# Reordering the first loads, and the waits on them, in an eight-core stack of four layers

### What is the reference?

```python
def _L0_attn_ref(x, W_qkv, W_out):
    qkv = x @ W_qkv.T                      # x is (8, 1024, 128), 16 heads of 8
    qkv = qkv.reshape(Bx, Tx, 3 * nH, Hs).transpose(0, 2, 1, 3)
    q, k, v = (qkv[:, :nH], qkv[:, nH:2 * nH], qkv[:, 2 * nH:])
    q = jax.nn.softmax(q, axis=-1) * Hs ** (-0.5)
    k_exp = jnp.exp(k - jnp.max(k, axis=2, keepdims=True))
    k_exp_cumsum = jnp.cumsum(k_exp, axis=2)
    kv_outer = jnp.einsum('bhtc,bhtd->bhtcd', k_exp, v)
    kv_cumsum = jnp.cumsum(kv_outer, axis=2)
    kv = kv_cumsum / (k_exp_cumsum[..., None] + 1e-09)
    xo = jnp.einsum('bhtc,bhtcd->bhtd', q, kv)
    return xo.transpose(0, 2, 1, 3).reshape(Bx, Tx, Dm) @ W_out.T
x = _layernorm(x + _L0_attn_ref(x, L0_attn_W_qkv, L0_attn_W_out))
x = _layernorm(x + _L0_ffn_ref(x, ...))
x = _layernorm(x + _L1_attn_ref(x, ...))
x = _layernorm(x + _L1_ffn_ref(x, ...))
```

### What does the change do?

SyncE issues the keys, then shape_c, the own tokens and w_moe; the foreign tokens, sel, b2 and w_l1 are issued behind the second set of keys. GpSimd sets its three constants first, and issues its five small tables when the first keys are in. ScalarE loads w_attn in two pieces, q and k first, the rest (v, out, gate) with a semaphore of its own. TensorE waits for shape_c at the first turning of exponents, for the second piece of w_attn at the first values, and loads its registers from place ahead of the first turning of the sums; VectorE loads its register behind its first queries. The first keep_clock has 6 matmuls where it had 7. Semaphores of the small tables are counted anew.

```diff
--- before.py
+++ after.py
@@ -475,14 +475,19 @@
         def _(sp):
 
             sp.dma_start(xT[0][:], io["keys_x"][0]).then_inc(s("x_in"), 16)
+            sp.dma_start(shape_c[:], io["shape_c"]).then_inc(s("const_in"), 16)
             sp.dma_start(x1[:, 0:T], io["token_x"][:, 0:T]).then_inc(s("own_in"), 16)
             sp.dma_start(w_moe, io["w_moe"].rearrange("p (b n) -> p b n", n=P)).then_inc(s("moe_w_in"), 16)
-            sp.dma_start(x1[:, T:], io["token_x"][:, T:]).then_inc(s("foreign_in"), 16)
-            sp.dma_start(w_l1[:], io["w_l1"]).then_inc(s("l1_w_in"), 16)
             for b in range(1, B):
 
                 sp.wait_ge(s("v_ps"), b + 1)
                 sp.dma_start(xT[0][:], io["keys_x"][b]).then_inc(s("x_in"), 16)
+                if b == 1:
+
+                    sp.dma_start(x1[:, T:], io["token_x"][:, T:]).then_inc(s("foreign_in"), 16)
+                    sp.dma_start(sel_raw[0:PARTS * KP, :], io["sel"]).then_inc(s("spread_in"), 16)
+                    sp.dma_start(b2_raw[0:PARTS * KP, :], io["b2"]).then_inc(s("spread_in"), 16)
+                    sp.dma_start(w_l1[:], io["w_l1"]).then_inc(s("l1_w_in"), 16)
 
             sp.wait_ge(s("window_ps"), 2 * (CH * (NF - 2) + 2))
             sp.dma_start(tern_w[:], io["tern_w"].rearrange("p (b n) -> p b n", n=P)).then_inc(s("tern_in"), 16)
@@ -495,14 +500,14 @@
         @block.gpsimd
         def _(pool):
             pl = nc.gpsimd
-            pl.dma_start(place[:], io["place"]).then_inc(s("place_in"), 16)
-            for dst, src in ((rank[:], io["rank"]), (bias_row[:], io["bias_row"]),
-                             (vec[:], io["vec"]), (ssm_w[:], io["ssm_w"]), (b2_raw[0:PARTS * KP, :], io["b2"]),
-                             (sel_raw[0:PARTS * KP, :], io["sel"])):
-                pl.dma_start(dst, src).then_inc(s("small_in"), 16)
             pl.memset(eps_c[:], EPS).then_inc(s("filled"), 1)
             pl.memset(one_c[:], 1.0).then_inc(s("filled"), 1)
             pl.memset(eps_in[:], EPS_IN).then_inc(s("filled"), 1)
+
+            pool.wait_ge(s("x_in"), 16)
+            pl.dma_start(place[:], io["place"]).then_inc(s("place_in"), 16)
+            for dst, src in ((rank[:], io["rank"]), (bias_row[:], io["bias_row"]), (vec[:], io["vec"]), (ssm_w[:], io["ssm_w"])):
+                pl.dma_start(dst, src).then_inc(s("small_in"), 16)
 
             steps = [0]
 
@@ -671,8 +676,8 @@
         @block.scalar
         def _(act):
             a = nc.scalar
-            act.dma_start(w_attn[:], io["w_attn"]).then_inc(s("attn_w_in"), 16)
-            act.dma_start(shape_c[:], io["shape_c"]).then_inc(s("const_in"), 16)
+            act.dma_start(w_attn[:, 0:2 * P], io["w_attn"][:, 0:2 * P]).then_inc(s("attn_w_in"), 16)
+            act.dma_start(w_attn[:, 2 * P:], io["w_attn"][:, 2 * P:]).then_inc(s("value_w_in"), 16)
             a.preload_act_table_set(LN_EXP)
             act.wait_ge(s("filled"), 3)
 
@@ -832,7 +837,7 @@
                     query_log(t + 1)
                 if t == 1:
                     weights_high(2)
-                    act.wait_ge(s("small_in"), 16 * 6)
+                    act.wait_ge(s("spread_in"), 16 * 2)
                     a.activation(sel[:].rearrange("p u n -> p (u n)"), sel_raw[0:PARTS * KP, :], ACT.Copy).then_inc(s("sel_done"), 1)
                 if ahead and t >= NO:
                     evac_kexp(t + 2, (0,))
@@ -856,7 +861,7 @@
                 if t == 2:
 
                     act.wait_ge(s("const_in"), 16)
-                    act.wait_ge(s("small_in"), 16 * 6)
+                    act.wait_ge(s("small_in"), 16 * 4)
                     a.activation(cmat_r[:], cmat, ACT.Copy)
                     a.activation(a_exp[:], a_log, ACT.Exp).then_inc(s("decay_step"), 1)
                     act.wait_ge(s("decay_step"), 1)
@@ -1108,6 +1113,8 @@
                 b = batch_of(t)
                 pe.wait_ge(s("kexpT_done"), b + 1)
                 ge(pe, s("val_done"), t)
+                if t == 0:
+                    pe.wait_ge(s("value_w_in"), 16)
                 for i, half in enumerate(key_parts(t)):
                     for c in range(CH):
                         at = half * TILE + c * P
@@ -1133,6 +1140,7 @@
             def turn_kexp(t, parts=(0, 1)):
                 b = batch_of(t)
                 if t == 0:
+                    pe.wait_ge(s("const_in"), 16)
                     pe.wait_ge(s("qsh_done"), 1)
                 ge(pe, s("zs_done"), t)
                 pe.wait_ge(s("kexpT_done"), b + 1)
@@ -1288,19 +1296,18 @@
                         t_.then_inc(s("gateT_ps"), 1)
 
 
-            keep_clock(7, 0)
+            keep_clock(6, 0)
             pe.wait_ge(s("attn_w_in"), 16)
-            pe.wait_ge(s("const_in"), 16)
             all_keys(0)
             queries(0)
             keep_clock(3, 0)
-            pe.wait_ge(s("place_in"), 16)
-            first_at = [pe.value_load(first_of[0:1, j:j + 1].bitcast(I32), min_val=0, max_val=(B - 1) * J) for j in range(B)]
             values(0)
             turn_kexp(0)
             keep_clock(1, 0)
             values(1)
             keep_clock(1, 0)
+            pe.wait_ge(s("place_in"), 16)
+            first_at = [pe.value_load(first_of[0:1, j:j + 1].bitcast(I32), min_val=0, max_val=(B - 1) * J) for j in range(B)]
             turn_sums(0)
             turn_kexp(1)
             for t in range(NF):
@@ -1413,7 +1420,7 @@
                 if spare:
                     pe.wait_ge(s("moe_done"), spare_tile(unit) + 1)
                 if what == "bias":
-                    pe.wait_ge(s("small_in"), 16 * 6)
+                    pe.wait_ge(s("small_in"), 16 * 4)
                     pe.wait_ge(s("l1_w_in"), 16)
                     for j in range(2):
                         mm(bank[:, 5, j:j + 1], in_w[:, j * P:(j + 1) * P], vcol("lns_b"), start=True, stop=True)
@@ -1711,7 +1718,7 @@
 
             def centre_out_weights():
 
-                dve.wait_ge(s("attn_w_in"), 16)
+                dve.wait_ge(s("value_w_in"), 16)
                 link(v_.reduce_sum(wmean[:, 0:1], wout_raw, axis=AX))
                 link(v_.tensor_scalar(wmean[:, 1:2], wmean[:, 0:1], -1.0 / P, None, ALU.mult))
                 v_.tensor_scalar(wout[:], wout_raw, wmean[:, 1:2], None, ALU.add).then_inc(s("wout_done"), 1)
@@ -1727,7 +1734,7 @@
             def mean_down_bias():
 
                 rows = slice(0, PARTS * KP)
-                dve.wait_ge(s("small_in"), 16 * 6)
+                dve.wait_ge(s("spread_in"), 16 * 2)
                 link(v_.reduce_sum(wmean[rows, 50:51], b2_raw[rows, :], axis=AX))
                 v_.tensor_scalar(wmean[rows, 51:52], wmean[rows, 50:51], -1.0 / P, None, ALU.mult).then_inc(s("b2_mean"), 1)
 
@@ -1831,14 +1838,14 @@
 
             v_.memset(zeros[:], 0.0).then_inc(s("zeros_done"), 1)
             dve.wait_ge(s("filled"), 3)
-            dve.wait_ge(s("place_in"), 16)
-            own_from = dve.value_load(mine[0:1, 0:1].bitcast(I32), min_val=0, max_val=BLOCK - 1)
             key_max(0)
             query_shift(0)
             key_sums(0)
             query_sum(0)
             denominator(0)
             query_less(0)
+            dve.wait_ge(s("place_in"), 16)
+            own_from = dve.value_load(mine[0:1, 0:1].bitcast(I32), min_val=0, max_val=BLOCK - 1)
             centre_out_weights()
             for t in range(NF):
                 more = t + 1 < NF
```

### What did one profiled run look like?

One profiled execution on the slowest core, in us unless ns is written; L12 is line 12 of the kernel. 1 busy time (PEld: TensorE's weight loads), 2 busy tenths in 40 slices (PEclk: granted clock), 3 DMA queues, 4 the chain that ended last, 5 costly groups with the idle time before them and its releaser, 6 DMA issues.

```text
span 555.2 us, 6729 instructions; the slowest of 8 cores (547.5 to 555.2 us)
## 1 busy us (share of the span) xinstructions
PE 491.4 (88%) x2064; PEld 323.9 (58%) x2064; DVE 412.1 (74%) x612; ACT 257.3 (46%) x426; POOL 348.1 (63%) x327
## 2 busy tenths in 40 slices
PE   3767767999999999694999999998999979988796
PEld 2535433655556564243776777776776557656575
DVE  0489997798888988666589868676666788887434
ACT  0233533434425442213544556554556634435996
POOL 3149855999999999930346675868584636564100
PEclk8799888999999999997799999999999999999899
DMA  8701000101101000000000000000000000000001
GB/s 210 254 27 38 9 30 1 38 1 39 38 1 38 0 1 18 21 0 1 0 1 1 1 1 2 1 1 0 2 2 0 1 1 2 0 1 2 0 1 38
DMA packets 3074, 11.42 MB, mean 21 GB/s; under 512 B 416, under 2 KB 1008, under 8 KB 2784
## 3 DMA queue, kind: packets, MB, share of 16 engines
q1 hardware_dynamic: 2448, 9.84, 5.6%
q10 hardware_dynamic: 288, 0.66, 0.5%
q0 software_dynamic: 304, 0.50, 0.4%
HBM read 10.47 MB, written 0.52 MB: 20 GB/s over the span
## 4 chain that ended last, share of the span: by engine, by line
PE 62%; DVE 20%; issue 6%; ACT 5%; POOL 3%; DMA 3%; DVEq 0%; ACTq 0%; POOLq 0%
PE bank L1188 10%; PE bank L1347 8%; PE bank L1349 7%; PE bank L1348 7%; PE bank L1209 6%; DMA shape_c<-in_shape_c 3%; PE bank L1378 2%; PE bank L1114 2%; PE bank L1099 2%; DVE work L1922 2%; DVE work L1914 2%; PE bank L1270 1%; PE bank L1557 1%; PE bank L1249 1%; DVE work L1629 1%
## 5 line engine op out<-in xcount | busy, mean ns | idle before, releaser
L641 POOL TENSOR_TENSOR h_lo<-work,h_hi 128x512 fp32r<-128x512 f32 x81 | 105.7, 1308 | 112.6 <-ACT h_hi L877 103.1
L962 ACT ACTIVATE work<-bank,vec 128x512 f32<-128x512 f32 x81 | 55.7, 687 | 84.8 <-PE bank L1349 81.5
L1914 DVE SCALAR_TENSOR_TENSOR work<-bank,vec,work 128x512 f32<-128x512 f32 x72 | 54.0, 750 | 35.5 <-ACT work L962 28.0
L1347 PE MATMUL bank<-t_hi,w_lo 128*128 128x512 f32 x162 | 78.5, 485 | 0.0
L526 POOL TENSOR_TENSOR work<-work 128x1024 f32<-128x1024 f32 x23 | 61.4, 2688 | 15.9 <-ACT work L709 9.5
L1349 PE MATMUL bank<-t_hi,w_hi 128*128 128x512 f32 x162 | 65.4, 404 | 0.0
L1348 PE MATMUL bank<-t_lo,w_hi 128*128 128x512 f32 x162 | 65.3, 403 | 0.0
L1922 DVE TENSOR_TENSOR work<-work,bank 128x512 f32<-128x512 f32 x72 | 49.5, 687 | 16.0 <-PE bank L1378 13.0
L877 ACT ACTIVATE h_hi<-work 128x512 fp32r<-128x512 f32 x81 | 50.6, 625 | 19.2 <-DVE work L1922 12.7
L526 POOL TENSOR_TENSOR x<-work 128x1024 f32<-128x1024 f32 x26 | 51.7, 1988 | 1.4 <-POOL b_part L550 0.3
L1696 DVE TENSOR_TENSOR work<-bank,work 128x512 f32<-128x512 f32 x36 | 24.3, 688 | 18.3 <-PE bank L1188 11.9
(11 more groups left out here) (326 smaller groups left out, 1088.7 us busy)
## 6 DMA issues: line engine op xcount, KB each, us to landing
xT<-in_keys_x SPq DMA_DIRECT2D x8, 512.0 KB, 3.5
x<-in_token_x SPq DMA_DIRECT2D x1, 1792.0 KB, 24.5
x<-in_w_moe SPq DMA_DIRECT2D x1, 1728.0 KB, 19.6
x<-in_token_x SPq DMA_DIRECT2D x1, 512.0 KB, 11.5
tern_w<-in_tern_w SPq DMA_DIRECT2D x1, 512.0 KB, 3.3
out<-work SPq DMA_DIRECT2D x4, 128.0 KB, 1.9
w_l<-in_w_l SPq DMA_DIRECT2D x1, 458.0 KB, 24.3
shape_c<-in_shape_c ACTq DMA_DIRECT2D x1, 384.0 KB, 14.8
```

Source lines behind the costliest of these rows:

```text
L641: pl.tensor_tensor(h_lo[v % DEEP][:], hid[v % DEEP], h_hi[v % DEEP][:].bitcast(F32), ALU.subtract).then_inc(s("h_lo_done"), 1)
L962: a.activation(silu[v % DEEP], bank[:, v % 2, :], ACT.Silu, bias=vcol("b1", u) if u < PAIRS else vcol("sb1")).then_inc(s("silu_done"), 1)
L1347: mm(to, w_lo[:, blk, :], hi, start=start, stop=False)
L1914: v_.scalar_tensor_tensor(upb[v % DEEP], bank[:, 2 + v % 2, :], vcol("b3", u), silu[v % DEEP], ALU.add, ALU.mult).then_inc(s("up_done"), 1)
```

### How fast was the old version?

| quantity | before |
|---|---|
| median of 3 runs | 553.88 us (553.54 to 554.25) |
| profiled execution: its own time | 557.04 us |
| its span, slowest core (core 0) | 555.2 us |
| spans of the 8 cores | 547.5 to 555.2 us |
| busy: PE, DVE, POOL, ACT | 491.4, 412.1, 348.1, 257.3 us |
| mean granted TensorE clock, by core | 0.956 to 0.962 |
| DMA rate in the first two slices of 13.9 us | 210 and 254 GB/s |

### Faster or slower?

Change in run time: +1.0%.

The changed kernel took 561.67 us as the median of 7 executions (558.40 to 602.59), the kernel before 553.88 us (553.44 to 554.25) in as many. The ratio is 1.0103, with a 95% interval of 1.0070 to 1.0136: slower by 1.0%.

A forecast was written before the change was run, and what follows sets the result against it. The prediction took the kernel to be bound, where the change acts, by its first loads (shape_c). 9.2 + 1.3 - 1.3 = 9.2 us on this core, taken as 8.9 us off the slowest, gave 545.0 us, range 541.8 to 549.0.

The forecast's parts named there:

- Taking the wait for shape_c from the first products: At TensorE's first key product: no longer waiting for shape_c, it starts at about 6.9 us, 9.2 us sooner.
- The 0.3 us set off for this: Other cores had a faster shape_c and gain less, so 8.9 us instead of 9.2 us off the slowest.
- Faster first products behind the warm-up: First four key matmuls, starting right behind the warm-up, take 2.4 us instead of 3.75 us: 1.3 us gained.
- Wait for place and the eight register loads: Before the first turning of the sums: TensorE's wait for place and eight register loads, charged together at 1.3 us.
- the 14 to 18 us expected: Landing time of place, issued by GpSimd at about 7.2 us; TensorE asks for it at about 15.5 us.
- Nearly all of it should reach the end: From the start to the kernel's end: nearly all of the 9.2 us summed on this core should reach the end.
- The rival for slower, 556 us by late tables and keys: place and third keys, queued behind 2.7 MB, spend the gain; later load order costs 2 us more; slower: chance 0.03.
- the foreign tokens queued ahead of them: 1792 KB queued ahead of the third keys; the work reading them is tens of us later, so nothing charged.

### Why was the prediction wrong?

**Main cause.** The changed kernel is slower because TensorE on two or more cores ran at a lower granted clock in every execution of the result; in the profiled one, a pair of cores was granted 0.81 from about 11 to about 170 us. There these two cores ended at 559.0 and 556.5 us, the other six at 545.2 to 549.2 us, and a kernel on 8 cores takes as long as its slowest. That this is the cause is shown by two later series of the same kernel, on two chips, in 11 of whose 12 executions it did not come: 550.79 us against 554.61 us before (ratio 0.9940), and 551.48 us against 554.10 us (0.9955). In the twelfth a pair had a mean clock of 0.918, like the pair of the profile (0.914 and 0.917), and the time was 560.10 us. Why the clock fell in all 7 executions of the result is not shown.

**Taking the wait for shape_c from the first products: 9.2 us, about right on core 0 of that profile and too much for the kernel.** The products on core 0 started 10.2 us sooner, at 5.91 instead of 16.07 us. But the other seven cores had started theirs at 11.4 to 13.3 us before and gained 4.7 to 7.1 us, since shape_c landed late on core 0 alone, and that execution took 557.04 us where the median was 553.88 us. The 0.3 us set off for this were too few, though the prediction itself named 12.0 us for shape_c on core 3.

**Faster first products behind the warm-up: 1.3 us, too little on the spot and nothing at the end.** The group took 1.88 us for 3.75, 470 ns an instruction where the prediction had taken 592 ns, so 1.9 us were gained there. At the end that is worth nothing that can be measured: without the warm-up the kernel took 551.65 us, with it 551.48 us on the same chip, as the turning of the sums waited for place and the register loads in both.

**Wait for place and the eight register loads: 1.3 us, the mis-sized term.** The two together measured 4.7 us on core 0 and 5.3 us on core 3. The landing of place was foreseen about right: the first load started at 13.7 us, when place landed, just ahead of the 14 to 18 us expected, and this left TensorE idle some 0.5 to 1.1 us. The loads were not: 4.2 us, as the kernel with a long warm-up shows, where place had landed 9 us before and the hole was still 4.22 us. One load takes 0.69 us to the next, in the sequencer that feeds TensorE. Before the change they stood right behind a long run of matmuls already queued, slow ones at half clock, and ran beside 7 us of them. The change put them behind a wait for ScalarE, with hardly a microsecond of queued matmuls in front. With the loads spread over eight rounds, and the wait for place gone with them, the undisturbed cores ended at 542.5 us instead of 547.8 us.

**Nearly all of it should reach the end: right, where the clock is undisturbed, for what was gained by the turning of the sums, and the step that failed in the result.** Core 3, undisturbed, began the turning of the sums 2.9 us sooner (23.42 to 20.57 us) and ended 3.4 us sooner. In the first of the later series the kernel gained 3.8 us (554.61 to 550.79 us); with 5.3 us for the loads and the wait in front of them that is 9.1 us, where the prediction had 10.5 us for the start and 1.3 us against it. So most of the expected gain went to the loads. The sentence took the clock of the hundred microseconds behind as given, and that turned what was left of it into a loss.

**The rival for slower, 556 us by late tables and keys, happened in a small part.** place did come to stand on the path, for about a microsecond; the keys did not: in the profile after, no engine of cores 0 and 3 waited for a set of keys behind the first, so nothing was rightly charged for the foreign tokens queued ahead of them. The late place and the loads left a gain of 3.8 us, and the loss came by the clock, which the prediction did not name.

**What stays open.** What sets the level off. In the result the kernel before stayed within 553.44 to 554.25 us and the changed one never got under 558.40 us, so the change seems to do something to it there; no run tested that under the conditions of the result. Four explanations were weighed. First, full clock and all cores in step at the first products: the kernel before with a long warm-up had both, at 14.4 to 16.0 us, and showed the level in its profile only in the last 100 us; two of its 11 executions had a pair lower, at 0.92 and 0.89. Second, the new order of loads by itself: with it and a start at 14.5 to 15.9 us one of 4 executions had a die at 0.92. Third, that cold first products are the cure: without the warm-up none of 18 executions on three chips had a pair at a mean of 0.911 to 0.918, though two had a whole die at 0.80 and 0.87; but the warm kernel had such a pair in only one of 12 on two of these chips, and on the third, where the warm kernel with its loads spread had cores at 0.92 or less in four of 6 executions, the kernel before had them in eight of 17, though it starts cold. Fourth, the chip or the hour alone: that leaves unexplained how the two kernels differed in the result, 7 of 7 executions against none of 7, though a drift of the chip while they were taken was not tested, and on one of the other chips it was the kernel before alone that had a lower clock, on a whole die in four of 11 executions. An early warm start of all cores in step may take part in it; it is not enough, as that same start gave a low pair in one of 12 executions on two chips. The cause of the level stays open.

The Trainium skill, TensorE: Matmul & The Clock Gate, section Seeing it yourself, tells of a limiter of peak current that takes a whole die to 13/16 of the clock once three of its cores run dense matmuls, and holds it while the load lasts. The level agrees: 0.81 is granted here, and a 128x512 matmul instruction of L1196 takes 698 ns at 100 to 165 us on core 0, against 592 ns in the first of the later series, where the clock is 1.00. The "whole die" does not agree in the profiled execution, where cores 2 and 3 lie on the die of cores 0 and 1 and kept 1.00; in other executions it fits, as in the one at 602.59 us, with all four cores of a die at 0.794 to 0.805. The condition does not agree either: in the first of the later series all eight cores worked 20.00 of 20 us at 100 to 120 us and had 1.00. Nor did the level hold while the load lasted: core 0 was back at 1.00 by 175 us with TensorE busy without a gap from 160 to 180 us.

### What carries over to other kernels?

Time register loads, and the landing of the table they read, like any other instruction of the engine that makes them (0.69 us each here, eight in a row 5.4 us), and put them behind the longest run of queued matmuls with no semaphore wait in it; when a stretch in front is sped up or moved, look at what had been hiding in its shadow. With 8 cores a gain of under 1% is smaller than what one pair's clock can take back, so read the granted clock core by core before the chain, and compare on more than one chip before a change of the start is called good or bad.

### What did the runs show of the hardware?

A third level of TensorE's clock, 0.81, between 0.5 and 1.00, came on neighbouring pairs of cores in every trace that shows it, and stays for a long stretch: 160 us near the start in one profile, the last 100 us in two others. The early one cost its cores 9 to 12 us (556.5 and 559.0 us beside a median of 547.5 us), the late one about 6 us (557.5 us beside a median of 551.2 us; 547.7 us beside 541.9 us). In executions without a trace all four cores of a die had mean clocks of 0.794 to 0.88, and ended 24 to 52 us behind the other die: 597 to 601 us beside 547 to 549 us in the result. How often a lower clock comes differs between series of one and the same kernel: in all of 7, none of 6 and one of 6 executions for the changed kernel; for the kernel before in 16 of 17 executions on one chip, four of 11 on a second and one of 11 on a third, while in the result all 7 lay within 0.8 us. A table of 8.5 KB that GpSimd issues took 8.4 us to land after 5.3 us and 10.7 us after 1.3 us, so an issue 4.0 us later cost it only 1.7 us: it landed at 13.7 instead of 12.0 us.
